# Layer 1: the norm of the prepared batch placed at the head of the turn

**Profile.** One profiled execution on the slowest core, in us unless ns is written; L12 is line 12 of the kernel. 1 busy time (PEld: TensorE's weight loads), 2 busy tenths in 40 slices (PEclk: granted clock), 3 DMA queues, 4 the chain that ended last, 5 costly groups with the idle time before them and its releaser, 6 DMA issues.

```text
span 1318.3 us, 18361 instructions
## 1 busy us (share of the span) xinstructions
PE 1099.5 (83%) x6530; PEld 725.7 (55%) x6552; DVE 599.6 (45%) x2176; ACT 412.3 (31%) x560; POOL 405.0 (31%) x352
## 2 busy tenths in 40 slices
PE   3798898739999999478999888888887369999996
PEld 2355565424666767346666566555554236566665
DVE  4687767570000000145666777687866621111111
ACT  2244344303211221115444334454444122222220
POOL 5433332023334343221221222232221051334433
PEclk9699999858999999769999999999998679999998
DMA  6644533062233341463333432234441421444321
GB/s 182 173 110 123 144 102 105 18 199 81 105 119 116 120 135 61 103 161 82 82 102 92 111 77 74 73 90 114 126 115 34 152 91 49 144 128 119 124 80 39
DMA packets 94749, 140.26 MB, mean 106 GB/s; under 512 B 17672, under 2 KB 74831, under 8 KB 94660
## 3 DMA queue, kind: packets, MB, share of 16 engines
q1 hardware_dynamic: 85444, 114.52, 30.6%
q0 software_dynamic: 9216, 24.58, 6.0%
HBM read 103.41 MB, written 35.66 MB: 105 GB/s over the span
## 4 chain that ended last, share of the span: by engine, by line
PE 59%; DVE 19%; issue 8%; DMA 7%; ACT 4%; POOL 1%; SPq 1%; POOLq 0%; DVEq 0%; ACTq 0%
PE PTT L1566 14%; PE PS L1577 7%; PE PS L1371 6%; PE PO L1430 6%; DVE JUNK L1070 6%; PE PTT L1415 4%; PE PM L1577 4%; PE PO L1577 4%; PE PM L1450 3%; DVE MX L1065 3%; PE PS L1394 3%; DMA YALL<-in_b 3%; ACT XINT L779 2%; DVE WREG L950 2%; PE PS L1379 2%
## 5 line engine op out<-in xcount | busy, mean ns | idle before, releaser
L1566 PE MATMUL PTT<-YALL,WREG 128*128 128x512 f32 x512 | 228.5, 603 | 8.7 <-ACT STK L837 5.0
L779 ACT ACTIVATE XINT<-PTT 128x1024 f32<-128x1024 f32 x160 | 161.0, 1025 | 100.5 <-PE PTT L1415 65.8
L1394 PE MATMUL PS<-STK 96*128 96x256 bf16 x768 | 143.6, 288 | 55.0 <-DVE MX L1070 28.1
L1566 PEld LDWEIGHTS PTT<-YALL,WREG 128*128 128x128 f32 x512 | 98.2, 193 | 130.0 <-issue 117.9
L1415 PE MATMUL PTT<-STK 99*128 99x256 bf16 (+1 forms) x768 | 137.6, 277 | 19.2 <-ACT XINT L779 11.7
L569 POOL TENSOR_TENSOR RSTD<-VE,POWH 128x2 f32<-128x2 f32 x48 | 34.3, 715 | 350.7 <-DVE VE L913 350.4
L1394 PEld LDWEIGHTS PS<-STK 96*128 96x128 bf16 x768 | 56.2, 99 | 140.3 <-DVE MX L1070 62.9
L1070 DVE CUSTOM_DVE_ANT_0 JUNK<-PS,XINT 128x256 bf16<-128x256 f32 x256 | 94.9, 417 | 53.8 <-PE PS L1394 53.0
L1577 PE MATMUL PS<-WREG,STK 128*128 128x256 f32 x512 | 113.1, 379 | 0.0
L1577 PEld LDWEIGHTS PS<-WREG,STK 128*128 128x128 f32 x512 | 97.3, 190 | 19.2 <-issue 6.7
L1070 DVE CUSTOM_DVE_ANT_0 JUNK<-PS,YALL 128x256 bf16<-128x256 f32 x256 | 94.1, 418 | 30.1 <-issue 20.8
(11 more groups left out here) (194 smaller groups left out, 1611.2 us busy)
## 6 DMA issues: line engine op xcount, KB each, us to landing
WREG<-in_w SPq DMA_DIRECT2D x32, 1024.0 KB, 5.8
query_key_parts<-QKP SPq DMA_DIRECT2D x24, 768.0 KB, 3.7
STK<-query_key_parts SPq DMA_DIRECT2D x96, 192.0 KB, 3.5
STK<-query_key_parts SPq DMA_DIRECT2D x96, 128.0 KB, 3.4
STK<-query_key_parts SPq DMA_DIRECT2D x96, 64.0 KB, 3.8
WREG<-in_ctxT SPq DMA_DIRECT2D x16, 256.0 KB, 3.5
WQKV<-in_wqkv SPq DMA_DIRECT2D x3, 768.0 KB, 5.3
Xall<-in_x SPq DMA_DIRECT2D x8, 256.0 KB, 6.7
```

Source lines behind the costliest of these rows:

```text
L779: nc.scalar.activation(PT[lc][pr % 4].rearrange("p h a t -> p (h a t)"), PTT[pr % 2][:, :, :].rearrange("p h k -> p (h k)"), ACT.Exp).then ...
L1394: ins = mm(bk[:, h * T:(h + 1) * T], QS[q.par][0:KSTK, 2 * hp + h, a * P:(a + 1) * P], KS[q.par][0:KSTK, 2 * hp + h, :], start=True, stop= ...
L1566: ins = mm(PTT[j // 2][:, j % 2, :], W1[par][:, c, f * P:(f + 1) * P], ZT[par][:, c, :], start=(c == 0), stop=(c == CT - 1))
```

**Timings so far.**

| what | value |
|---|---|
| median of three executions | 1319.22 us |
| profiled execution, own time | 1320.66 us |
| profiled execution, span | 1318.3 us |
| TensorE matmul busy | 1099.5 us (83%) |
| VectorE busy | 599.6 us (45%) |
| ScalarE busy | 412.3 us (31%) |
| GpSimd busy | 405.0 us (31%) |
| mean granted TensorE clock | 0.93 |
| chain that ended last | PE 59%, DVE 19%, issue 8%, DMA 7%, ACT 4% |

**Task.**

```python
def _layernorm(x, axis=-1, eps=1e-05):
    m = jnp.mean(x, axis=axis, keepdims=True)
    v = jnp.var(x, axis=axis, keepdims=True)
    return (x - m) / jnp.sqrt(v + eps)

# layer 0: attention, then experts
x = x + _L0_xattn_ref(_layernorm(x), ctx, ctx, mask, ...)
x = x + _L0_ffn_ref(_layernorm(x), ...)
# layer 1: query = normed rows, key and value = ctx, a decay on the scores
Q = proj(query, wq, bq); K = proj(key, wk, bk); V = proj(value, wv, bv)
scores = einsum('bhqd,bhkd->bhqk', Q, K) / sqrt(Dk) - time_decay * |i - j|
x = x + einsum('bhqk,bhkd->bhqd', softmax(scores), V) @ wo.T + bo
# layer 2 (self attention) and the second experts
x = x + _L1_ffn_ref(_layernorm(x), ...)
```

**Modification.** For layer 1, statistics, aggregate, epsilon and `norm_apply` on VectorE go to where layers 0 and 2 have theirs (behind the copy of the maxima, ahead of the first `score`), with the same wait on the loaded sums of the experts and the same wait on the transposes of the batch before. GpSimd's power goes to the head of its turn. In layer 2 the second norm stays among the last maxima.

```diff
@@ gpsimd body
-                if lp in (0, 2):
+                if lp is not None:
                     rstd(0, v_lnp, nln(lp, z.n) + 5)
...
-                if lp == 1:
-                    rstd(0, v_lnp, nln(lp, z.n) + 5)
@@ vector body
-                if lp in (0, 2):
-                    if lp == 0:
+                if lp is not None:
+                    if lp == 1:
+                        dve.wait_ge(s_xl[z.batch(1) // 2], 16)
+                    elif lp == 0:
...
-                if lp in (0, 2):
-                    if lp == 0:
+                if lp is not None:
+                    if lp < 2:
                         wait(dve, p_a, 4 * (z.n - 1) + 1)
                     for a in range(TT):
-                        if lp == 0:
+                        if lp < 2:
                             norm_apply(st, 0, XNS, prepared_rows, a, prepared, v_xn)
...
                 score(4, 0)
...
-                if lp == 1:
-                    dve.wait_ge(s_xl[z.batch(1) // 2], 16)
-                    rows = prepared_rows
-                    st = Steps(dve, v_lnp, nln(lp, z.n))
-                    norm_stats(st, 0, rows, 0)
-                elif lp == 2:
+                if lp == 2:
...
-                if lp in (1, 2):
+                if lp == 2:
                     norm_stats(st, 0, rows, 1)
                 score(5, 0)
...
-                if lp in (1, 2):
+                if lp == 2:
                     norm_spread(st, 0)
                 score(5, 1)
                 score(6, 0)
-                if lp in (1, 2):
+                if lp == 2:
                     dve.wait_ge(p_a, 4 * (z.n - 1) + 1)
                     norm_apply(st, 0, XNS, rows, 0, powers + 1, v_xn)
                 score(6, 1)
-                if lp in (1, 2):
+                if lp == 2:
                     norm_apply(st, 0, XNS, rows, 1, powers + 1, v_xn)
```

**Predicted.** In layer 1 turns TensorE was taken to bound the first half, VectorE the second. Five turns at about 1.0 us give 5 us, turn 7 adds 0.7: 1319.2 - 5.7 = 1313.5 us, range 1308.5 to 1317.5 us.

**Outcome.** The edit hardly moved the run time (-0.29%).

The kernel with the norm of layer 1 at the head took 1315.12 us (median; before 1319.22 us), a ratio of 0.9971 with a 95% interval of 0.9957 to 0.9985: about 3.8 us faster by the ratio, 2.0 to 5.7 us by its ends.

What follows compares the result with a forecast made beforehand.

Steps and rivals of the forecast that it cites:

- The head is free: Head of a layer 1 turn: VectorE idles 1.26 us before the residual and 5.76 us behind it, so the norm adds nothing.
- The way to a slower kernel: Filled head delays five turns by 2.1 us, tail returns 1 us: near 1325 us; slower by over 0.3% given 0.04.
- The statistics bring nothing: Second half of the turn: without the two statistics VectorE waits there for weighted values instead, so their time is not gained.
- Aggregates and epsilon: Second half of the turn, behind the waiting heads: taking them out of VectorE's tail gains 0.20 + 0.17 us a turn.
- The two applies: Second half of the turn: taking them out gains 0.41 us each, less an overlap of about 0.08.
- Five turns: Layer 1 turns of the full form: about 1.0 us gained in each, 5 us in all.
- The ramp: Turn 7, maxima but no shifted scores: could give 2.1 us, but its successor may wait for stacked parts; counted 0.7 us.

**Why the prediction was right, and the term that it sized wrong.**

The cause of the gain is VectorE's time leaving the second half of five turns of layer 1. A full turn went from 28.5 to 27.86 us at full clock. With the norm moved in these five turns alone the kernel took 1313.44 us, a ratio of 0.9966 (0.9952 to 0.9980) to before, against 0.9971 (0.9957 to 0.9985) for the whole change; with it moved in the three ramp turns alone the ratio was 1.0014 (0.9997 to 1.0031). The prediction was 1313.5 us in a range of 1308.5 to 1317.5 us; the kernel took 1315.12 us. The range and the direction held, the sum was too large: 5.7 us against about 4. Part of even that closeness is luck, as the five turns were put too high and the three ramp turns too low.

- **The head is free.** Predicted: statistics and aggregates fit the 1.26 us wait before the residual, power and applies the 5.76 us behind it. They did: the residual starts 2.30 us into the turn instead of 2.26 us, the first maximum at 8.75 us instead of 8.71 us, and VectorE still waits 4.08 us there. The way to a slower kernel that was named, a head that delays every turn by 2.1 us, did not come.
- **The statistics bring nothing.** Predicted, because a group of heads behind them waits for weighted values anyway. After the change VectorE waits 0.57 us for that group, and with only the statistics moved a turn still took 28.51 us (another one 28.64 us).
- **Aggregates and epsilon, 0.37 us predicted.** With the applies left in the tail and the rest at the head a turn took 28.18 us, 0.33 us less than before.
- **The two applies, 0.66 us predicted: this is the failed term.** They brought 0.32 us (28.18 to 27.86 us). In turn 12 they held VectorE for 0.32 + 0.33 us. The prediction took a tail without a gap on VectorE for one in which every microsecond taken out comes back. But the last weighted values, ready at 728.67 us, were then only 0.49 us ahead of VectorE, which came for them at 729.16 us. Taking out the applies does not make these values earlier: TensorE computes them behind a score whose bank VectorE has read before the first apply. From the third group of heads on VectorE to the last weighted values on TensorE it took 2.61 us before, 2.28 us with all but the applies moved, and 2.28 us with the applies moved too; so the 0.49 us stayed when only the rest was moved, and they were all that the applies could win. With the applies gone VectorE is done with its maximum early and starts the last heads as the values are written, 721.76 against 721.70 us. From the start of one maximum to the heads behind it takes 0.54 us where it took 0.34 us: 0.20 us given back. Most of the other 0.13 us is in two instructions that now take more of VectorE's time: the last transpose of heads holds it for 0.44 us where it held it for 0.37 us, and the maximum behind it for 0.35 us where it was 0.32 us. That this is so because they now stand behind a pause fits the other transposes of that turn (0.44 us behind a wait, 0.38 us without one), but no run tests it.
- **Five turns.** Predicted 5 us. At full clock four turns gave 0.63 us each, and the first of the five, in which no output projection runs yet, 0.52 us (27.47 us, against 27.99 us with the ramp turns alone changed): 3.0 us in all.
- **The ramp, 0.7 us predicted.** The reason given was that the turn with maxima but no shifted scores could give back all its 2.1 us if its successor did not wait for stacked parts. In the traces that turn got shorter by 1.0 to 1.1 us, in each of the three kernels that have its norm at the head (16.18 to 16.34 us against 17.30 and 17.31 us in the three that have not), and the turn behind it ran at a granted clock of 1.00 instead of 0.96 or 0.97. But the kernel with the ramp turns alone changed was as a whole not faster than before, so this gain is shown in its stage and not in the time. The term was sized too low for its stage, and the prediction gave no step from 2.1 to 0.7 us that the traces bear out: the start of that turn did not move, and its own maxima gave the microsecond. The 15.44 us that VectorE waited for a power behind GpSimd's subtractions looked like a large gain and was none: TensorE's wait for the DMA of the stacked parts grew from 2.35 to 9.71 us in its place, and its scores started at the same point (25.94 against 25.92 us into the ramp).
- **The clock moves the ruler.** The profiled executions lie 7.1 us apart and the medians 4.1 us. Two of the five turns before had a granted clock of 0.94 and were 0.56 and 0.60 us longer for it; none after had, but a later turn that the change does not touch went from 28.52 us at 1.00 to 29.26 us at 0.94. The turns hint that the change itself keeps the clock up: with the norm's spread and applies in the tail the clock fell in 5 of 12 full turns of three traces, and with the spread or all of it at the head in none of 12. The mean granted clock of the whole executions does not bear it out for the full change (0.9334 against 0.9345), so this stays a hint.

What stays open: why the microsecond of the ramp, plain in the stage, does not appear in the whole time of the kernel with the ramp turns alone changed. The kernel with only the statistics moved took about 2 us more than before; its granted clock was lower (0.9326 against 0.9345 in the mean), which by the runs of the kernel before goes with about 1.1 us, an estimate.

**What to carry to other kernels.**

Work taken out of a stretch where an engine never pauses comes back only up to the slack of the next producer: look how early each input was ready (here 0.49 us) before counting a removal whole, and count nothing that stands ahead of a wait that stays. A long wait in the trace, such as 15.44 us for a power, is worth only the distance to the next thing waited for, here a DMA that came no earlier. For changes of 0.3%, compare equal stages at equal granted clock: nearly all turns repeat to 0.05 us where whole executions differ by several us.

**What the runs showed of the hardware.**

- **An apply beside GpSimd's add waits it out.** Two applies in a row took 0.73 us where GpSimd was idle, and 1.60 us at the head of every changed turn, where GpSimd's bias add of 1.26 us starts 0.14 us before them; one apply of that stretch took up to 1.28 us, against 0.41 us before. It cost nothing only because VectorE waits 4 us there, but it is most of why VectorE's busy time rose from 599.6 to 609.5 us with the same instructions: with the applies left in the tail a full turn has 18.70 us of VectorE, with them at the head 19.87 us. The Trainium skill, "SBUF — State Buffer", section "Who interferes with whom", says that VectorE and GpSimd share a pair of ports that a `tensor_scalar` may take in a two-port mode, and that the later of the two blocks until the first is done. The trace agrees with the blocking: the first apply, the later of the two, ends at 700.99 us (699.71 + 1.28), 0.16 us behind the recorded end of the add (699.57 + 1.26 = 700.83 us). Which mode the apply takes no run shows; alone it lasts 0.41 us, about as long as a `tensor_tensor` of the same 128x256 (0.42 us).
- **Short stretches of 1.2 GHz in a steady pipeline.** In turns of equal work and equal order the granted clock was 1.00 in some and 0.94 in others, at 28.51 and 29.07 us. The time of an execution goes with its mean granted clock: in the 31 runs of the kernel before, 0.001 less goes with 0.58 us more, and among the nine executions of the kernel after, the one at 0.940 took 1312.35 us and the one at 0.929 took 1318.09 us, a wider spread than the change itself.
- **Where the clock fell.** In every one of these full turns where it fell, it did so some 24 us after the turn's start, in the tail in which TensorE waits for VectorE's reads of the score banks, or just behind it. The windows view of the kernel before has TensorE busy 2.93 of 4.00 us there, at a granted clock of 1.00, and at 1.2 GHz (0.50) a little later:

```profile
636.00:640.00 4.00, 2.93 (x33) 1.58 (x32) 3.97 (x21) 1.38 (x2) 0.70 (x1) 1.00 0.79 180
641.30:644.20 2.90, 2.90 (x21) 1.63 (x14) 2.52 (x12) 0.00 (x0) 1.27 (x1) 0.50 0.95 189
```

  At the same place in a changed turn TensorE is busy 3.21 us, and the clock stays up:

```profile
632.27:636.27 4.00, 3.21 (x34) 1.85 (x34) 3.43 (x18) 1.53 (x2) 0.00 (x0) 1.00 0.75 182
```

  The turn of the kernel after in which the clock fell, its norm still in the tail, has the 2.93 us again. But so has the turn behind the first one shown, in which the clock did not fall; what decides between the two is not shown.
